# Reading the first two shared tiles' rows ahead of the shared weights, and splitting the weights' third piece later

**Trace summary.** One profiled execution on the slowest core, in us unless ns is written; L12 is line 12 of the kernel. 1 busy time (PEld: TensorE's weight loads), 2 busy tenths in 40 slices (PEclk: granted clock), 3 DMA queues, 4 the chain that ended last, 5 costly groups with the idle time before them and its releaser, 6 DMA issues.

```text
span 527.5 us, 10464 instructions
## 1 busy us (share of the span) xinstructions
PE 476.1 (90%) x2445; PEld 284.5 (54%) x2446; DVE 261.0 (49%) x753; ACT 150.3 (28%) x269; POOL 123.3 (23%) x134
## 2 busy tenths in 40 slices
PE   3989999999999999999779987999989999899970
PEld 1445344363636354353327665677766766677750
DVE  3214146273644445372636877555556557645420
ACT  0001112020303021020222435445455545534320
POOL 1000000000000000000000245354645553655531
PEclk9999999999999999999889999999999999999985
DMA  8999999999999999999945566998758776555642
GB/s 212 395 420 425 389 425 417 407 423 402 424 400 424 406 421 417 408 425 424 406 161 167 114 234 142 311 236 221 196 120 240 180 226 177 104 89 114 103 58 37
DMA packets 28231, 149.04 MB, mean 283 GB/s; under 512 B 4072, under 2 KB 4200, under 8 KB 16424
## 3 DMA queue, kind: packets, MB, share of 16 engines
q1 hardware_dynamic: 15832, 123.08, 58.9%
q0 software_dynamic: 8720, 20.21, 20.3%
q10 hardware_dynamic: 3664, 5.57, 3.4%
HBM read 133.84 MB, written 15.01 MB: 282 GB/s over the span
## 4 chain that ended last, share of the span: by engine, by line
PE 73%; DMA 11%; issue 5%; DVE 3%; ACT 3%; ACTq 1%; POOLq 1%; DVEq 0%; POOL 0%; SPq 0%
PE b L724 19%; PE scores L576 16%; PE b L600 15%; DMA out<-y_sb,add_at 7%; PE b L564 6%; PE b L527 4%; PE scores L724 4%; PE scores L539 2%; PE b L590 2%; DMA h_rows<-h 1%; DMA w_qk<-in_wk 1%; PE b L747 1%; PE b L613 1%; DMA taken<-h_rows,take_at 1%; ACT w_hi L944 1%
## 5 line engine op out<-in xcount | busy, mean ns | idle before, releaser
L600 PE MATMUL b<-ctx_rows,probs_t 125*64 125x512 f32 (+1 forms) x384 | 87.4, 606 | 0.0
L576 PE MATMUL scores<-ctx_cols,g_t 128*64 128x500 f32 x384 | 85.0, 586 | 0.9 <-DVE g_t L1102 0.9
L445 POOL TENSOR_TENSOR rstd<-var_eps,neg_half 128x1 f32<-128x1 f32 x16 | 8.8, 550 | 268.2 <-DVE var_eps L1064 268.2
L486 POOL DMA_INDIRECT out<-y_sb,add_at x34 | 57.4, 1688 | 57.5 <-issue 22.9
L1331 DVE TENSOR_TENSOR w_lo<-w_raw,w_hi (+1 forms) x33 | 39.7, 1223 | 44.7 <-ACT w_hi L944 43.0
L724 PE MATMUL b<-w_hi,taken_hi 128*128 x136 | 54.6, 402 | 1.1 <-ACT taken_hi L955 1.1
L724 PE MATMUL b<-w_lo,taken_hi 128*128 x136 | 53.8, 396 | 0.0
L600 PEld LDWEIGHTS b<-ctx_rows,probs_t 125*64 125x64 f32 (+1 forms) x384 | 26.7, 140 | 49.2 <-issue 48.3
L576 PEld LDWEIGHTS scores<-ctx_cols,g_t 128*64 128x64 f32 x384 | 26.2, 136 | 48.0 <-issue 46.6
L469 POOL DMA_INDIRECT taken<-h_rows,take_at x34 | 34.2, 1005 | 39.4 <-issue 26.2
L944 ACT CAST w_hi<-w_raw (+1 forms) x33 | 33.8, 1049 | 24.9 <-PE scores L724 9.0
(11 more groups left out here) (229 smaller groups left out, 683.3 us busy)
## 6 DMA issues: line engine op xcount, KB each, us to landing
ctx_rows<-in_ctx SPq DMA_DIRECT2D x48, 1024.0 KB, 16.1
ctx_cols<-in_ctx_t SPq DMA_DIRECT2D x32, 1500.0 KB, 19.2
w_raw<-in_experts SPq DMA_DIRECT2D x11, 1536.0 KB, 7.1
h_rows<-h ACTq DMA_DIRECT2D x16, 115.5 KB
taken<-h_rows SPq DMA_DIRECT2D x7, 264.0 KB, 2.9
out<-xs ACTq DMA_DIRECT2D x2, 784.0 KB
shared_raw<-in_shared SPq DMA_DIRECT2D x1, 1536.0 KB, 27.0
xs<-in_x ACTq DMA_DIRECT2D x12, 112.0 KB
```

The lines of the kernel that those rows point to most:

```text
L486: nc.gpsimd.indirect_dma_start(out[:, :], bass.IndirectOffsetOnAxis(ap=add_at[i][:, 0:1], axis=0), y_sb[:, i * DIM:(i + 1) * DIM], None, c ...
L576: last = nc.tensor.matmul(scores[HALF * b:HALF * (b + 1), n, 0:CHUNK], g_t[:, k, HALF * b:HALF * (b + 1)], ctx_cols[:, at:at + CHUNK], sta ...
L600: last = nc.tensor.matmul(b3[HALF * b:HALF * (b + 1), :], probs_t[0:rows_in(p), at:at + HALF], ctx_rows[0:rows_in(p), g, b, c * DIM:(c + 1 ...
```

**Old kernel.**

| what | value |
|---|---|
| time, median of 3 | 531.44 us (530.27 to 532.05) |
| profiled execution | 529.8 us, span 527.5 us |
| TensorE busy | 476.1 us (90%) |
| VectorE, ScalarE, GpSimd busy | 49%, 28%, 23% |
| read of one shared tile's rows | 264.0 KB, median 2.9 us to landing |
| read of the shared weights | 1536.0 KB, issued at 242.3 us, 27.0 us to landing |
| DMA rate, 263 to 268 us | about 320 to 390 GB/s |
| store of pair 6's rows, in the chain that ended last | from 260.60 us, 7.86 us |
| second tile's low part on VectorE; first product that uses it | 281.47 us, 0.68 us; 283.81 us |

**Computes.**

```python
x = x + attention(layernorm(x), ctx)          # 16 batches, 56 text rows, 1500 context rows, width 512
h = layernorm(x)
scores = sigmoid(h @ gate_w.T) + bias         # 16 experts, the best 4 for each row
topk_w, topk_idx = top_k(scores, 4)
topk_w = topk_w / (sum(topk_w) + 1e-20)
cw = sum(one_hot(topk_idx, 16) * topk_w[..., None], axis=1)
z = silu(h @ Wg) * (h @ Wu) * cw              # for each expert
out = z @ Wd, summed over the experts
out = out + silu(h @ Sg.T) * (h @ Su.T) @ Sd.T   # the shared expert, on all 896 rows
return x + out
```

**Modification.** The reads of tiles 0 and 1 are issued ahead of the read of the shared weights, each behind a wait for the last pair whose rows it holds. The reads of tiles 2 to 6 keep their order. ScalarE copies tile 0's high part before it splits the weights. VectorE takes the lists of pair 6 and tile 0's low part first, then two pieces of the shared weights, then the last pair's attention rows and their normalisation, then the third piece. TensorE waits for two pieces before tile 0's gate and up products, and for the third before its down products.

```diff
--- before.py
+++ after.py
@@ -383,6 +383,12 @@
                 reload_rows(r)
             reload_cols(PAIRS - 2)
             reload_rows(PAIRS - 2)
+            def load_shared_rows(t):
+                sp.dma_start(taken[t % 2][:, :], h_rows[t * P:(t + 1) * P, :]).then_inc(shared_taken[t % 2], 16)
+
+            for t in range(2):
+                sp.wait_ge(h_stored, (t + 2) * 32 + 16)
+                load_shared_rows(t)
             sp.dma_start(shared_raw[:], shared).then_inc(shared_loaded, 16)
             sp.wait_ge(init_ready, 1)
             sp.dma_start(h_rows[TOKENS:TOKENS + P, :], zero_rows[:]).then_inc(init_stored, 16)
@@ -401,14 +407,12 @@
                 sp.wait_ge(raw_loaded, k * 16)
                 sp.sem_inc(raw_ready, THIRDS)
 
-            for t in range(SHARED):
-                if t == 0:
-                    sp.wait_ge(h_stored, (PAIRS - 1) * 32 + 16)
-                if t > 1:
-                    sp.wait_ge(tt_ready, t - 1)
+            sp.wait_ge(h_stored, (PAIRS - 1) * 32 + 16)
+            for t in range(2, SHARED):
+                sp.wait_ge(tt_ready, t - 1)
                 if t == SHARED - 1:
                     sp.wait_ge(h_stored, PAIRS * 32 + 16)
-                sp.dma_start(taken[t % 2][:, :], h_rows[t * P:(t + 1) * P, :]).then_inc(shared_taken[t % 2], 16)
+                load_shared_rows(t)
             sp.wait_ge(plan_ready, 1)
             sp.wait_ge(cols_used, KD * PAIRS)
             load_raw(0)
@@ -776,7 +780,7 @@
             shared_transpose(0)
             attend(last_pair, 2)
             pe.wait_ge(rank_read, last_pair)
-            pe.wait_ge(shared_lo_ready, THIRDS)
+            pe.wait_ge(shared_lo_ready, THIRDS - 1)
             up_hi(0, 0, shared_hi, shared_lo, 0)
             up_lo(0, 0, shared_hi, 0)
             shared_transpose(1)
@@ -787,6 +791,7 @@
             shared_transpose(2)
             gate(last_pair, scores[:, 2, :])
             pe.wait_ge(x1_ready, PAIRS)
+            pe.wait_ge(shared_lo_ready, THIRDS)
             down(0, 0, shared_hi, shared_lo, 0)
             up_hi(2, 0, shared_hi, shared_lo, 0)
             ranks(last_pair)
@@ -933,6 +938,8 @@
             softmax(last_pair)
             copy_probs_t(last_pair)
             store_h(last_pair - 1)
+            act.wait_ge(tt_ready, 1)
+            nc.scalar.copy(taken_hi[:].rearrange("p k n -> p (k n)"), b4[:, :]).then_inc(taken_hi_ready, 1)
             act.wait_ge(shared_loaded, 16)
             act.wait_ge(fold_ready, KD + 3)
             for n in range(THIRDS):
@@ -990,7 +997,6 @@
                         thirds_hi(n)
                     act.reg_mov(done, upto)
 
-            taken_to_hi(0)
             half(0, 0)
             taken_to_hi(1)
             store_acc(0, 1)
@@ -1395,15 +1401,19 @@
             body(last_pair)
             rank_rows(last_pair - 1)
             enter(last_pair - 1)
-            dve.wait_ge(shared_loaded, 16)
-            for n in range(THIRDS):
+            def shared_third_lo(n):
                 dve.wait_ge(shared_hi_ready, n + 1)
                 nc.vector.tensor_tensor(shared_lo[:, n * THIRD:(n + 1) * THIRD], shared_raw[:, n * THIRD:(n + 1) * THIRD],
                                         shared_hi[:, n * THIRD:(n + 1) * THIRD], ALU.subtract
                                         ).then_inc(shared_lo_ready, 1)
+
             take_lists(last_pair - 1)
             taken_to_lo(0)
+            dve.wait_ge(shared_loaded, 16)
+            shared_third_lo(0)
+            shared_third_lo(1)
             finish_attention(last_pair, 2 * PAIRS - 1)
+            shared_third_lo(2)
             shared_silu(0)
             taken_to_lo(1)
             z_to_lo(0)
```

**Predicted.** TensorE's wait for tile 0's rows was the bound, then the shared weights' landing and split; tile 0 starting 2.9 us sooner gave 531.4 - 2.9 = 528.5 us, between 526.5 and 530.3, with chance 0.81 for faster.

**After the run.** Faster: a run takes 0.59% less time than it did.

| | before | after |
|---|---|---|
| median | 532.27 us (530.27 to 536.55, 20 runs) | 528.58 us (526.67 to 532.64, 20 runs) |
| ratio | 1 | 0.9941, 95% interval 0.9924 to 0.9958 |
| profiled execution | 529.8 us, span 527.5 us | 529.65 us, span 527.4 us |

The kernel is faster by 0.6%, about 3.1 us by the ratio. The two profiled executions differ by only 0.15 us, however: that of before (529.8 us) was faster than each of its 20 timed runs (the fastest took 530.27 us), that of after was slower than its median. So the profiles show the mechanism, but their spans do not show the gain.

What follows compares the result with a forecast made beforehand.

Steps and rivals of the forecast that it cites:

- all that follows moves along: Behind tile 0's start: everything there depends on TensorE and moves along, 531.4 - 2.9 = 528.5 us.
- the 2.9 us of tile 0's start: Shared tiles: tile 0's products start at 274.1 us instead of 276.96 us, 2.9 us sooner, set by the weights' split.
- faster attention products: Last sixteen attention products, 4.81 us: may run faster with no idle stretch; helps only if weights land earlier than assumed.
- The late third piece: Third low piece, 1.2 us on VectorE, behind the last normalisation: TensorE still has over a microsecond before needing VectorE's next results.
- way to a slower kernel: Expert stage, TensorE busy 143.52 us: denser start lowers clock 0.96 to 0.93, costs 4.6 us, 533.1 us; slower 0.05.

**Why the time came out as predicted, and where a step was off.**

**The main cause.** The kernel before stands still at the start of the shared tiles because it reads tile 0's rows only behind the store of pair 6, which it does not need. In its trace TensorE waits 3.32 us for that read, and the granted clock then falls, so that the sixteen last attention products take 4.81 us instead of 3.65 us. With the reads early, the first product of tile 0 hangs on the split of the shared weights (ScalarE makes the high parts, VectorE the low parts). The split starts behind the later of two things: the landing of the weights, at 270.6 to 271.3 us in all six traces with the reads ahead of them, whether the attention stage ends early or late, and ScalarE's copy of tile 0's high part, which follows the attention stage closely. From the products of pair 6's lists, which stand between the second and the third group of the last attention products, to tile 0's first product it is 9.0 to 11.0 us in three traces with the old reads. With the whole change it is 7.2 us where the attention ends early and 5.2 us where it ends late. In times, the whole change took 528.58 us against 532.27 us (ratio 0.9941, 0.9924 to 0.9958), and twice more it came out at 0.9925 and 0.9917. With the two reads behind that of the weights, but without the wait for pair 6's store, the kernel still took 529.28 us (ratio 0.9961).

**The sum.** Forecast were 2.9 us less (531.4 to 528.5 us); the ratio gives 3.1 us in that comparison and 4.0 and 4.4 us in the two others. The first product of tile 0 was forecast for 274.1 us and started at 274.51 us. Most of the difference lies in the weights: forecast to land at 270.6 us, since 528 KB of rows pass ahead of them at 380 GB/s, they landed at 270.90 us, 1.62 us later than before, which is about 330 GB/s. The rate that was used is the upper end: in the trace of before, DMA moved 321 to 380 GB/s in each microsecond from 263 to 267 us and 204 GB/s in the next. The Trainium skill says in "DMA: Bandwidth & Descriptors", section "Two DMAs through the same engine are not ordered", that within one queue of one DMA engine descriptors start in order; by that rule rows issued first delay what is issued behind them, and the trace agrees, with these 1.62 us. With the rows' reads issued behind the weights, the weights landed at 269.3 us again.

**The step that failed: that all that follows moves along.** The prediction took the 2.9 us of tile 0's start as the gain of everything behind it. In the first trace of the change the start was 2.45 us sooner and the next tile only 0.95 us, since the clock fell again: TensorE stood 2.57 us in front of the weights' pieces, and tile 0's products then came 0.43 us apart instead of 0.23 us. The forecast had almost no idle stretch there. It let the last attention products keep their 4.81 us of before and end at 273.8 us, 0.3 us ahead of tile 0; with the first wait gone they ran at full clock, took 3.65 us and ended at 271.9 us. It had named faster attention products only as a possible gain, and did not follow the idle stretch that they open to the products behind it.

**Why the size was right all the same.** In part by chance, since the single figure stood for executions of two kinds. They differ in when the attention stage ends: in the ten traces the products of pair 6's lists start anywhere from 267.3 to 269.9 us, with and without the change. If they start early, the change brings 0.7 to 1.0 us at the second tile (one trace with the old reads, two of the change). If they start late, it brings more: the changed kernel then starts the second tile's high part at 278.72 us, having stood only 0.56 us and kept its clock, while the kernel with the old reads and only the third piece late started it at 282.01 us, 3.3 us later. Nine extra transposes ahead of the last pair's work, 1.9 to 2.2 us on TensorE, made the stage late on purpose. The kernel before with them took 533.18 us, the changed kernel 528.19 us; the 5.0 us between them match the 5.1 us between their second tiles (283.23 and 278.12 us). A median gain of 3 to 4 us would fit a mixture of executions with about 1 us and with 3 to 5 us; how often each kind occurs was not measured. That the gain is made at the shared tiles, and not by chance behind them, shows in all ten traces together: from the second tile's high part to the end of the span it is 246.3 to 248.3 us in each, 246.9 to 248.3 us with the old reads and 246.3 to 248.1 us with the early ones.

**The late third piece.** The prediction held it to be free on VectorE, and it was: ready at 279.1 us, with the down products that need it at 285.1 us. What it did not say is how little the early reads show without it. With early reads and all three pieces split first, the kernel took 531.31 us (ratio 0.9988, 0.9957 to 1.0019). The first product then starts at 276.07 us in its trace, the idle stretch is 2.13 us even though the attention ended late, and the clock falls. Against the late trace of the whole change, the second tile is 2.5 us later: 0.9 us from the start, 1.6 us from the slower products. With the third piece late and the old reads, the kernel took 531.00 us (ratio 0.9993, 0.9964 to 1.0022). Neither part alone shows a gain, though each interval still allows some 0.4%; together they bring 0.6 to 0.8%.

**The clock.** The forecast's way to a slower kernel, a denser start that lowers the clock in the expert stage, did not occur: the clock of 320 to 480 us is 1.00 in both traces. In each trace taken, the half rate (1.2 GHz) at the shared tiles came behind an idle stretch of 2.1 to 3.7 us, and it did not come where TensorE had stood 1.2 us or less. The Trainium skill tells in "TensorE: Matmul & The Clock Gate", section "HAM oscillation — how this bites in real kernels", of a kernel whose waits for DMA make each next burst start at half rate; the traces agree, with 0.43 us instead of 0.23 us for a product, though in one of them the first three products behind the wait still came at the full rate. A try to fill the wait with 20 transposes kept the clock up but ran 1.2 us past the moment at which the pieces were ready, and that kernel took 530.60 us, 2.6 us more than the change alone, most of which is not explained. So the price of the clock fall was not measured by itself in a time; the 1.6 us above are read from two traces.

**What stays open.** Whether the reads' place in the queue matters once the wait for pair 6 is gone: with the reads behind the weights the kernel took 529.28 us (ratio 0.9961, 0.9934 to 0.9987), and the interval holds the first ratio of the whole change, 0.9941. Why the attention stage ends early or late: part of it is the half rate behind an earlier wait of TensorE, 3.86 us long (the granted clock from 257 to 263 us is 0.72 in the traces with an early end and 0.50 to 0.52 in the latest ones), part is there before that wait. Also why single executions lose or gain another 1 to 2 us between the second shared tile and the end; in the pair of traces compared here 0.9 us of it stand at one wait for a scatter (1.84 against 0.94 us), which was not isolated.

**What to carry to other kernels.**

Where a read waits for a counter of stores, look which store it needs: a wait for the last one puts a slow store and the read's latency on the path, and drags the path along with every delay ahead of it. When such a wait is taken away, follow the next limit and the idle stretch in front of it as well; here the slower products behind idle stretches of 2.1 to 3.7 us cost another 1.2 to 2.1 us, and two edits that showed nothing alone brought 0.6 to 0.8% together. And compare landmarks in several traces before the gain of a small change is read from two: the spans of the first two profiles differed by 0.1 us where the medians differed by 3.7 us.

**What was not expected of the hardware.**

More work for TensorE can come out sooner. With nine extra transposes ahead of the last pair's work, 2.16 us on TensorE, the second shared tile of the changed kernel started 1.5 us sooner (278.12 against 279.63 us in the first trace): the idle stretch in front of the weights' pieces was 0.56 us instead of 2.57 us, and the granted clock stayed at 1.00. The medians, 528.19 us with them and 527.94 us without them on the same chip, are equal within their spread, as the late attention stage occurs by itself in other executions.

Where the clock falls need not be where TensorE stands: in the kernel with all pieces split first it stood from 273.9 to 276.1 us, and the granted clock was 0.99 or more up to 277 us and 0.50 from there to 279 us, while the products were already running (windows: length, busy PE, PEld, DVE, ACT, POOL; granted clock; DMA share, GB/s):

```profile
276.00:277.00 1.00, 0.93 (x4) 0.83 (x5) 0.79 (x2) 0.00 (x0) 0.00 (x0) 0.99 0.00 0
277.00:278.00 1.00, 1.00 (x5) 0.70 (x4) 0.85 (x2) 0.00 (x0) 0.00 (x0) 0.50 0.00 0
```
